# Groups of two batches with two GRUs in flight, in a graph network kernel on one core

### What is the reference?

```python
# GRU, three iterations on h = x
a = adj @ h                                  # in and out halves of the weights act on the same a
z = sigmoid(lin(cat(a, a), w3) + lin(h, u3))
r = sigmoid(lin(cat(a, a), w4) + lin(h, u3))
hv = tanh(lin(cat(a, a), w5) + lin(r * h, u5))
h = (1 - z) * h + z * hv
x1 = layernorm(x + h)
# linear attention
rel = adj.T * (q @ k.T); rel = rel / norm(rel, axis=2)
x2 = layernorm(x1 + rel @ v)
# 8-head softmax attention with adj == 0 masked, projection, o + layernorm(o) * gamma + beta
x3 = layernorm(x2 + o + ln(o))
# graph attention
h3 = x3 @ W; e = leaky_relu(s1[:, None] + s2[None, :]) * adj
out = layernorm(x3 + elu(softmax(e) @ h3 + beta * h3))
```

### What does the change do?

`GB` goes from 4 to 2, so there are 32 groups in place of 16. A GRU tile is still 128 x 512, but now it holds both halves `c` of two batches in one PSUM bank, so one operation does what was one of two. The GRU's buffers, banks and semaphores exist twice, chosen by the group's parity, and its steps are cut into two streams, `one` (first half) and `two` (second half): a loop body runs `one` of group n, `two` of n-1, `lin` of n-2, `att` of n-3 and `end` of n-4, under new order strings. The f16 copy of r*h goes from VectorE to ScalarE. TensorE issues the products that need only the high part before it waits for the low part. Several shared buffers get a home of their own, and the first x is loaded ahead of the weights.

```diff
-GB = 4
+GB = 2
 NG = B // GB
 T = GB * N
+W = KC * T
+LEAD = 6
...
+GRU_HALF = 14
+def one_steps():
+    return [("one",) + s[1:] for s in gru_steps()[:GRU_HALF]]
+def two_steps():
+    return [("two",) + s[1:] for s in gru_steps()[GRU_HALF:]]
...
 MERGE = {
-    "pe": "eggalaegeaaeggaeallgalggglaelgleagaeagalaaeggaaealeaaeggaaegaeglalgeaglaaellaggagglagaggae"
-           "aggageleg",
+    "pe": "tateoaetalllaooletoolettoteeoletealeatlaaeooltaoteattoteaalotaeoalttaoaeae",
...
+AGE = dict(one=0, two=1, lin=2, att=3, end=4)
...
+class Signal2:
+    def __init__(self, ctx, nc, name, per_group, step=1):
+        self.sems = [ctx.enter_context(nc.semaphore(name + s)) for s in ("_e", "_o")]
...
-        hT = sb("hT", [P, KC, T])
-        xT = sb("xT", [P, KC, T])
+        hT = sb2("hT", [P, KC, T])
...
-        SA = [bank(f"SA{i}") for i in range(2)]
-        SG = [bank(f"SG{i}") for i in range(2)]
-        ST = [bank(f"ST{i}") for i in range(2)]
-        SL, SE = [bank("SL")], [bank("SE")]
+        SH, SC = [bank("SH_e"), bank("SH_o")], [bank("SC_e"), bank("SC_o")]
+        ST, SL, SE = [bank("ST0"), bank("ST1")], [bank("SL")], [bank("SE")]
...
-            body(-2, ("gru", "lin"))
-            body(-1, ("gru", "lin", "att"))
-            with eng.Fori(0, NG - 4) as g:
-                body(g, ("gru", "lin", "att", "end"))
-            body(NG - 4, ("gru", "lin", "att", "end"), more=False)
-            body(NG - 3, ("lin", "att", "end"))
-            body(NG - 2, ("att", "end"))
-            body(NG - 1, ("end",))
+            for n in range(1, LEAD):
+                body(0, n, [s for s in ALL if n >= AGE[s]])
+            with eng.Fori(0, (NG - LEAD) // 2) as pair:
+                body(pair, LEAD, ALL)
+                body(pair, LEAD + 1, ALL)
+            for n in range(NG, NG + 4):
+                body(0, n, [s for s in ALL if n - AGE[s] < NG])
...
+            def project_hi(dst, weight, k_act, first):
+                for c in range(KC):
+                    for k in range(KC):
+                        for part in range(2):
+                            r = pe.matmul(dst[:, c * T:(c + 1) * T], weight[part][:, k, c * P:(c + 1) * P], k_act[0][:, k, :],
+                                          start=first and c == 0 and k == 0 and part == 0, stop=False, skip_group_check=True)
+                return r
+            def project_lo(dst, weight, k_act, last):
+                for c in range(KC):
+                    for k in range(KC):
+                        r = pe.matmul(dst[:, c * T:(c + 1) * T], weight[0][:, k, c * P:(c + 1) * P], k_act[1][:, k, :],
+                                      start=False, stop=last and k == KC - 1, skip_group_check=True)
+                return r
...
+                if step == "reset":
+                    wait(pe, a_hi, g, it + 1)
+                    project_hi(state, WR, aTs[o], False)
+                    wait(pe, a_lo, g, it + 1)
+                    project_lo(state, WR, aTs[o], True).then_inc(r_ps.of(g), 1)
...
+                if step == "gated":
+                    wait(act, rh_f, g, it + 1)
+                    act.activation(rhs_[o][0][:, :, :], rh[o][:, :, :], ACT.Copy).then_inc(rh_hi.of(g), 1)
...
-                    for c in range(KC):
-                        wait(dve, r_t, g, k0 + c + 1)
-                        dve.scalar_tensor_tensor(out=rh2[:, c, :], in0=t_reset[:, c, :], scalar=1.0, in1=h[:, c, :],
-                                                 op0=ALU.add, op1=ALU.mult).then_inc(rh_f.sem, 1)
-                        wait(dve, rh_f, g, k0 + c + 1)
-                        dve.tensor_copy(rhs_[0][:, c, :], rh2[:, c, :]).then_inc(rh_hi.sem, 1)
+                    dve.scalar_tensor_tensor(out=rh[o][:, :, :], in0=t_reset[o][:, :, :], scalar=1.0, in1=hT[o][:, :, :],
+                                             op0=ALU.add, op1=ALU.mult).then_inc(rh_f.of(g), 1)
```

More of the change, by code:

```diff
@@ L37, with gru_steps @@
 SLOPE = 0.2
-GRU_STEPS = ("spread", "keep", "reset", "gated", "fresh", "update", "candidate", "blend", "state", "nodes")
-def gru_steps(more):
-    out = []
+LEAD = 6
+def gru_steps():
+    iteration = ("spread", "keep", "reset", "gated", "fresh", "update", "candidate", "blend", "state", "nodes")
+    out = [("gru", "next_x", 0)]
     for it in range(ITERS):
[L47 to L50, removed]
-    return out
+        out += [("gru", s, it) for s in iteration]
+    return out
+GRU_HALF = 14
[3 more added lines that the diff above has]
+    return [("two",) + s[1:] for s in gru_steps()[GRU_HALF:]]
 def lin_steps():
-    t = [("ln", 0), ("ln_out", 0), ("x1T", 0), ("x1T", 1), ("q1T", 0), ("q1T", 1), ("v1", 0), ("v1", 1), ("rel", 0)]
+    t = [("ln", 0), ("ln_out", 0), ("x1T", 0), ("q1T", 0), ("v1", 0), ("rel", 0)]
     t += [("out1", b) for b in range(GB)] + [("mix1", 0), ("ln", 1), ("ln_out", 1)]
@@ L84 @@
 MERGE = {
-    "pe": "eggalaegeaaeggaeallgalggglaelgleagaeagalaaeggaaealeaaeggaaegaeglalgeaglaaellaggagglagaggae"
-           "aggageleg",
[L87 to L92, removed]
-}
+    "pe": "tateoaetalllaooletoolettoteeoletealeatlaaeooltaoteattoteaalotaeoalttaoaeae",
+    "act": "laeatolleaeteotoltalotetteoooletelealaaoeltteattaetoolotataaolaaeaatoeoaet",
+    "dve": "altoalealettoleooteteolttoeelatateelatlelaoaolttoeoaaoettataaoaetaletaeoao",
+    "pool": "laoetatotoeoaaaaaetaateelttoelalaleattaelalaooaaetleloteoottetotlteeoltoeo",
+}
+ALL = ("one", "two", "lin", "att", "end")
+AGE = dict(one=0, two=1, lin=2, att=3, end=4)
 def body_order(engine, streams):
-    steps = {"g": gru_steps(True), "l": lin_steps(), "a": att_steps(), "e": end_steps()}
+    steps = {"o": one_steps(), "t": two_steps(), "l": lin_steps(), "a": att_steps(), "e": end_steps()}
     out = [steps[c].pop(0) for c in MERGE[engine]]
@@ L101, in body_order, with __init__, back, has @@
     return [s for s in out if s[0] in streams]
+class Group:
+    def __init__(self, pair, number):
+        self.half, self.odd = pair + number // 2, number % 2
+        self.known = isinstance(pair, int)
+        self.n = 2 * pair + number
+    def back(self, k):
+        return Group(self.half, self.odd - k)
+    def has(self, k):
+        return not self.known or self.n >= k
 class Signal:
-    def __init__(self, ctx, nc, name, per_group, step=1, base=0):
+    def __init__(self, ctx, nc, name, per_group, step=1):
         self.sem = ctx.enter_context(nc.semaphore(name))
         self.per_group, self.step = per_group, step
-        self.base = base
-    def setup(self, eng):
-        eng.sem_inc(self.sem, self.base)
+    def of(self, g):
+        return self.sem
     def at(self, g, k):
-        return (g * self.per_group + k) * self.step + self.base
+        return (g.n * self.per_group + k) * self.step
+class Signal2:
+    def __init__(self, ctx, nc, name, per_group, step=1):
+        self.sems = [ctx.enter_context(nc.semaphore(name + s)) for s in ("_e", "_o")]
+        self.per_group, self.step = per_group, step
+    def of(self, g):
+        return self.sems[g.odd]
+    def at(self, g, k):
+        return (g.half * self.per_group + k) * self.step
 def build(nc, x, adj, w3_w, w3_b, u3_w, u3_b, w4_w, w4_b, w5_w, w5_b, u5_w, u5_b, Wq, Wk, Wv,
@@ L125, in sb, with sb2, hilo2, sig @@
             return ctx.enter_context(nc.sbuf_tensor(name, shape, dt))
+        def sb2(name, shape, dt=F32):
+            return [sb(name + s, shape, dt) for s in ("_e", "_o")]
         def hilo(name, shape):
             return sb(name + "_hi", shape, F16), sb(name + "_lo", shape, F16)
-        def sig(name, per_group, step=1, base=0):
-            return Signal(ctx, nc, name, per_group, step, base)
+        def hilo2(name, shape):
+            return [hilo(name + s, shape) for s in ("_e", "_o")]
+        def sig(name, per_group, step=1):
+            return Signal(ctx, nc, name, per_group, step)
+        def sig2(name, per_group, step=1):
+            return Signal2(ctx, nc, name, per_group, step)
+        def flat(t):
+            return t[:, :, :].rearrange("p a b -> p (a b)")
         ident = sb("ident", [P, P])
@@ L136, in build @@
         no_edge = sb("no_edge", [P, N])
-        half = sb("half", [P, 6 * GB])
+        half = sb("half", [P, GB])
         gru_bias = sb("gru_bias", [P, 3, KC])
@@ L234, in ln_sig @@
             return s, (k if k < 2 else k - 2) * s.per_group // (2 if k < 2 else 3)
[L236 to L239, removed]
+        x1_hi, x1_lo, x2_hi, x2_lo, x3_hi, x3_lo = (sig(n, 1) for n in ("x1_hi", "x1_lo", "x2_hi", "x2_lo",
+                                                                        "x3_hi", "x3_lo"))
@@ L277, in tile, with wait, wait_old @@
             return banks[i % len(banks)]
+        def wait(eng, s, g, k):
+            eng.wait_ge(s.of(g), s.at(g, k))
+        def wait_old(eng, s, g, back, k):
+            if g.has(back):
+                wait(eng, s, g.back(back), k)
         def tile_full(eng, g, name, k):
             i, _, _, s = TILE[name, k]
[L282 to L289, removed]
```

(195 more changed lines are left out.)

582 lines of the change are left out of this document (254 added, 328 removed).

### Where does the old version spend its time?

How to read it: one execution, slowest core, us unless ns; L and a number is a source line. 1 busy time by engine, 2 the same in 40 slices (tenths; PEclk the granted TensorE clock), 3 DMA queues, 4 the chain that set the end, 5 groups by cost and what they waited for, 6 DMA issues and landing times. The chain is left out here.

```text
span 1704.8 us, 31350 instructions
## 1 busy us (share of the span) xinstructions
PE 1440.6 (85%) x10657; PEld 905.5 (53%) x10657; DVE 1423.7 (84%) x2891; ACT 922.5 (54%) x2447; POOL 748.4 (44%) x535
## 2 busy tenths in 40 slices
PE   6778999899998989898999989898998989865533
PEld 3444555556565656556565656555564656544321
DVE  4555779899898989899899999898999999977663
ACT  3334565747384655647384756647483746534421
POOL 2344244464535364463536363553635353613221
PEclk9888999999999999999999999999999999977755
DMA  5000202020101102020101102020201102010100
GB/s 153 1 26 1 63 1 63 2 73 2 52 21 37 37 0 74 0 74 0 55 19 38 36 0 74 0 74 0 61 12 42 32 8 54 1 50 13 38 13 12
DMA packets 61470, 55.88 MB, mean 33 GB/s; under 512 B 8688, under 2 KB 60400, under 8 KB 61424
## 3 DMA queue, kind: packets, MB, share of 16 engines
q1 hardware_dynamic: 61424, 55.28, 11.8%
HBM read 21.70 MB, written 8.39 MB: 18 GB/s over the span
## 5 line engine op out<-in xcount | busy, mean ns | idle before, releaser
L457 POOL TENSOR_TENSOR rhTs_lo<-rh,rhTs_hi 128x512 f16<-128x512 f32 x96 | 129.9, 1354 | 453.2 <-DVE rhTs_hi L933 453.2
L822 ACT ACTIVATE ex<-sm,nmax 128x128 f32<-128x128 f32 x512 | 197.8, 389 | 28.3 <-DVE nmax L1037 28.2
L474 POOL TENSOR_TENSOR rstd<-vareps,half 128x4 f32<-128x4 f32 x80 | 93.3, 1167 | 137.1 <-DVE vareps L972 135.4
L616 PE MATMUL SA<-ident,hT 128*128 128x128 f32 x384 | 60.7, 289 | 70.4 <-DVE hT L941 46.2
L467 POOL TENSOR_TENSOR hTs_lo<-hT,hTs_hi 128x512 f16<-128x512 f32 x64 | 74.7, 1187 | 95.5 <-ACT hTs_hi L783 95.5
L860 DVE SCALAR_TENSOR_TENSOR pTs_lo<-ST,pTs_hi 128x512 f16<-128x512 f32 x128 | 83.5, 683 | 28.8 <-ACT pTs_hi L718 28.7
L1034 DVE TENSOR_TENSOR sm<-ST,no_edge 128x512 f32<-128x512 f32 x128 | 87.6, 684 | 23.9 <-PE ST L668 21.9
L517 PE MATMUL SG<-aTs_hi,WR_hi 128*128 128x512 f16 x192 | 78.6, 409 | 33.2 <-DVE aTs_lo L860 33.1
L517 PE MATMUL SA<-adjT_hi,hNs_hi 128*128 128x128 f16 x384 | 84.7, 250 | 21.5 <-DVE rh L954 16.9
L718 ACT ACTIVATE aTs_hi<-SA 128x512 f16<-128x512 f32 x96 | 57.3, 598 | 81.4 <-PE SA L519 79.0
L462 POOL TENSOR_TENSOR cand<-cand,hT 128x512 f32<-128x512 f32 x64 | 84.0, 1320 | 37.4 <-ACT cand L778 36.9
(11 more groups left out here) (253 smaller groups left out, 5270.9 us busy)
## 6 DMA issues: line engine op xcount, KB each, us to landing
x_in<-in_x SPq DMA_DIRECT2D x16, 512.0 KB, 5.1
x_keep<-in_x SPq DMA_DIRECT2D x16, 512.0 KB, 4.5
qst<-q2s_hi SPq DMA_DIRECT2D x128, 64.0 KB, 2.0
kst<-k2s_hi SPq DMA_DIRECT2D x128, 64.0 KB, 2.0
out_x<-y_end SPq DMA_DIRECT2D x16, 512.0 KB, 3.2
qst<-q2s_lo SPq DMA_DIRECT2D x64, 64.0 KB, 2.0
kst<-k2s_lo SPq DMA_DIRECT2D x64, 64.0 KB, 2.0
ex<-in_L_gnn_w_qkv SPq DMA_DIRECT2D x1, 768.0 KB, 6.0
```

Of the source, the lines that this page charges most:

```text
L457: pool.tensor_tensor(rhs_[1][:, c, :], rh2[:, c, :], rhs_[0][:, c, :], ALU.subtract)\
L474: pool.tensor_tensor(rstd[:, k, :], vareps[:, k, :], half[:, 0:GB], ALU.pow)\
L616: r = pe.transpose(SA[c][:, b * N:(b + 1) * N], hT[:, c, b * N:(b + 1) * N], ident[:, :])
L822: r = act.activation(ex[:, k % 4, j * N:(j + 1) * N], sm[:, k % 2, j * N:(j + 1) * N], ACT.Exp, bias=nmax[:, k, j:j + 1], accum_out=rsum[: ...
```

### How fast was the old version?

| what | value |
|---|---|
| median of 3 runs | 1706.05 us (1702.96 to 1707.72) |
| the profiled execution | 1706.61 us, span 1704.8 us |
| TensorE matmul (PE) busy | 1440.6 us, 85% of the span, 10657 matmuls |
| VectorE (DVE) busy | 1423.7 us, 84% |
| ScalarE (ACT) busy | 922.5 us, 54% |
| GpSimd (POOL) busy | 748.4 us, 44% |
| mean granted TensorE clock | 0.924 |

### What happened to the run time?

Slower: a run takes 0.61% more time than it did.

The change made the kernel slightly slower: 1715.7 us (1709.4 to 1722.2, 20 runs) against 1706.05 us, a ratio of 1.0061 (1.0046 to 1.0077).

A forecast was written before the change was run, and what follows sets the result against it. VectorE and TensorE were taken to bound the kernel together. From 1706 us the forecast took 53 for the middle, 34 for the drain and 30 for the fill: about 1590 us, 1530 to 1675 in 8 cases of 10.

The forecast's parts named there:

- the middle of the span: Steady stretch between start and end: four batches take about 91 us in place of 95.1, saving 53 us over some 13 groups.
- Halving the group hardly changes TensorE's load: TensorE, whole run: two half-width matmuls cost about one whole; 3456 split matmuls at some 4 ns add about 14 us.
- VectorE's load falls to about 86 us: VectorE, per four batches in the middle: from 87.5 us, losing 4.4 for the r*h copy, gaining small repeated operations.
- VectorE's idle from 7.6 to about 5 us, so four batches take about 91: Middle, per four batches: a second GRU in flight fills waits and TensorE starts earlier on high parts; 91 from 95.1 us.
- Start and end are half as deep: Fill and drain, 90 and 68 us: a third of the fill and half of the drain go, saving 30 and 34 us.
- The strongest way to the other side: Middle: badly fitting orders and dependent-step waits make four batches take 103 us, 1746 us in total; slower had chance 0.09.

### Why was the prediction wrong?

The forecast was 1590 us (1530 to 1675), faster; the change measured 1715.7 us against 1706.05, 0.6% slower. The step that failed is the middle of the span: four batches were to take about 91 us in place of 95.1, worth 53 us over 13 of them, and they took 99.9, which costs 62.

**The main cause is a cost that the prediction did not have: code loading at the loop's jump.** Buffers chosen by the group's parity need a loop of two bodies. That loop has about 1850 TensorE instructions, the old one about 1420. At each of 12 jumps back TensorE stands still twice, for 5.5 us together, the other engines run dry, and the clock falls from 2.4 to 1.2 GHz; a body with the jump takes 54.2 us and one without it 46.1. Written out, without a jump, the same operations in the same order took 1624.6 us. So the stall costs 91 us and the rest of the change gains 81. With 5 jumps in place of 12 the time was 1663.9 us. With two bodies in the loop of the old kernel the gap appeared there too, at all 5 jumps, for 11 us in all; with 208 of 880 products taken out of the new loop (about 1450 instructions) it was gone at all 12, and with it the fetches. The kernel before shows no fetch of instructions in the middle of its span, the kernel after 10 of 16 KB in every iteration, and each of the 24 stops ends 2.2 to 3.1 us behind the start of a fetch. That the stops are waits for code follows from this and from the lengths of loop at which they come and go; no record names what ended them.

The Trainium skill, page "Runtime: NRT & Kernel Launch", section "Instruction fetch mechanics", says that code is streamed through a small store per engine, 2048 instructions for TensorE, in blocks of 16 KiB or 256 instructions, and that a taken branch to a place outside a window of two blocks must wait for its block. The size of the fetches and the stall agree. The window does not: the loop of about 1420 instructions is much longer than two blocks and jumps back with no fetch at all, and there the measurement decides. The page does not say how long a loop stays loaded; here one of about 1850 did not, though it is under 2048.

**"Halving the group hardly changes TensorE's load"** held: four batches keep it busy for 86.4 us in the written-out kernel (1119.5 / 12.96) and for 86.7 before (1093.9 / 12.62). The forecast also had the number of added matmuls, 3456 over the run (four batches take 880 in place of 664), and priced them at 14 us in all. It used the count for columns and never for the length of the loop's code.

**"VectorE's load falls to about 86 us" per four batches** was right in direction and too small. In the written-out kernel it is 1075.1 / 12.96 = 83.0, from 87.5. The copy to ScalarE is one part; besides it one GRU product of VectorE went from a mean of 907 to 689 ns at the same size, and one of the linear attention from 959 to 476, while a layer norm operation of the softmax attention (`ln_o`) went the other way, from 402 to 1140 and 1074.

**"VectorE's idle from 7.6 to about 5 us, so four batches take about 91"** is the second step that failed. Even without the stall they take 92.6, so VectorE's idle rose to 9.6 us. The middle gained 2.5 us per four batches in place of 4.1. The reason given was that VectorE and TensorE bound the kernel together. With 208 of TensorE's 880 products left out the pace stayed (92.8 us), but some products start later in that kernel, so this speaks against the reason and does not refute it. What is left is a web of dependent steps in fixed orders with VectorE at 90%; which chain of it binds stays open.

**"Start and end are half as deep", 30 and 34 us.** The forecast counted them in VectorE's work at the middle's pace: 90 us of fill and 68 of drain. Counted so, the written-out kernel has 160.1 / 83.0 = 1.93 units in the first 250 us and 110.4 / 83.0 = 1.33 in the last 171.4, and at 92.6 us a unit that leaves 71 us of fill and 48 of drain. The gains are 18 us in place of 30 and 20 in place of 34; the pace has the remaining 45 of the 83 us between the spans (1704.8 to 1621.4). Counted in TensorE's matmuls the start gains 28 us and the end 15. Either way the ends gave about 40 us of the 64 that were forecast.

**The strongest way to the other side** was named as badly fitting orders and dependent steps, at 103 us for four batches. The pace came out near it, 99.9 us, but by another cause, so that is no point for the forecast: the same orders run at 92.6 once no jump stalls them.

### What carries over to other kernels?

Before a loop body is doubled, for parity buffers or for smaller tiles, count the instructions that the busiest engine has in it, loads of weights included: here the loop stayed loaded at about 1420 and 1450 TensorE instructions and did not at about 1850. A jump cost 7 to 8 us there, and 2 us in the old kernel with about 2830, where one stop took the place of another wait. In a profile the sign is idle time that "issue" ends at the top of the loop, in the midst of a run of equal matmuls, together with an instruction queue in the DMA view that is busy in the steady state. A way out is fewer jumps or none (1715.7, 1663.9 and 1624.6 us with 12, 5 and 0 of them), but a loop that stays loaded can be better still: 1605 against 1626 us for the same work written out.

### What did the runs show of the hardware?

- Writing a loop out cost something where the loop stayed loaded: 6 us (0.31%) for the kernel before, 21 us (1.3%) for the kernel after with 208 of 880 products left out. Why was not found.
- A stall of about 5.5 us on TensorE cost 7.4 to 8.1 us in the changed kernel, with the slow clock and the engines run dry behind it; one of 3.1 to 3.6 us cost 2.2 us in the kernel before with two bodies in its loop.
- The same code of TensorE takes 7.1 fetches of 16 KB per four batches when it is written out and 10 in a loop that it does not fit.
- VectorE's operations had no fixed price here. In the kernel after, the layer norm's `ln_o` takes 1140 and 1074 ns at 128x256, and the same form on other tiles 404 to 410. Both slow ones that were looked at in the timeline lie under GpSimd operations that follow one another without a break (GpSimd from 905.25 to 907.69 us, VectorE from 905.63 to 907.84); that these slow them is not shown. The group rows of VectorE after, 250 to 1450 us (count, busy us, mean ns, idle before):

```profile
L1028 DVE TENSOR_SCALAR ln_o<-proj_o_o,meanvar,rstd 128x256 f32<-128x256 f32 x24 | 26.4, 1140 | 0.0
L1028 DVE TENSOR_SCALAR ln_o<-proj_o_e,meanvar,rstd 128x256 f32<-128x256 f32 x24 | 24.8, 1074 | 0.0
...
L1028 DVE TENSOR_SCALAR x<-y_end,meanvar,rstd 128x256 f32<-128x256 f32 x48 | 17.5, 406 | 0.0
```
